# Cross-attention with scores turned to keys on the rows, in units of two query heads, and x loaded once

## The edit

The attention is restructured, and the loads with it. Scores come with keys on the rows, so no probabilities are transposed; the products are plain fp32 with 32 contraction rows, in two halves of two row tiles each. A unit is now (j, pair, b): two query heads of each of four K/V heads, 8 units in place of 16. VectorE takes for each 32x32 block the maximum over the keys with a transposing reduction, TensorE transposes these maxima, four small VectorE operations spread the negated maximum as a high and a low part over a masked matrix, and TensorE adds it into the scores in PSUM by a product with ones. One exponential of 128x1024 follows; the sums of the probabilities are a second product, with ones, beside the one with V, and the division is made on the output (`inverse`, `y_norm`). Queries and keys need no high and low parts. x is loaded once, behind most of the K/V inputs; the biases and the scale come as one array behind it, not as three broadcast loads at the start. The output projection is cut into eight parts of four steps, each added to x. The factor -4 goes onto the last weights, on ScalarE. The order lists are rewritten.

```diff
 LOADS = (
-    ("x", 0), ("raw", 0), ("raw", 1), ("raw", 2), ("raw", 3), ("raw", 4), ("x", 1), ("raw", 5), ("raw", 6),
...
+    ("raw", 0), ("raw", 1), ("raw", 2), ("raw", 3), ("raw", 4), ("raw", 5), ("raw", 6), ("x", 0), ("raw", 7),
+    ("raw", 8), ("const", 0), ("x", 1), ("raw", 9), ("raw", 10), ("raw", 11), ("raw", 12), ("raw", 13),
...
 DVE_STEPS = (
...
+    ("v_out", 0), ("x_norm", 1), ("v_out", 1), ("xt_out", 1, 0), ("xt_out", 1, 1), ("split_lo", 11),
+    ("split_lo", 13), ("split_lo", 14), ("make_scale",), ("key_max", 0), ("key_max", 1), ("spread_max", 0),
...
 PE_STEPS = (
...
+    ("kv_chunk", 6), ("transpose_x", 0, 0), ("transpose_x", 0, 1), ("kv_chunk", 7), ("transpose_x", 1, 0),
+    ("transpose_x", 1, 1), ("q_head", 0, 0, 8), ("q_head", 1, 0, 8), ("q_head", 2, 0, 8), ("q_head", 3, 0, 2),
...
+    ("scores", 4, 0), ("attend", 3), ("scores", 4, 1), ("scores", 5, 0), ("scores", 5, 1),
+    ("project", 0, 2, 4), ("turn_max", 4), ("project", 1, 0, 3), ("add_max", 4), ("project", 1, 3, 4),
+    ("project", 2, 0, 1), ("attend", 4), ("scores", 6, 0), ("turn_max", 5), ("project", 2, 1, 3),
...
-            act.dma_start(bqk_s[:, :], bqk).then_inc(const_loaded, 16)
-            act.dma_start(bv_s[:, :], bv.partition_broadcast(P)).then_inc(const_loaded, 16)
-            act.dma_start(scale_s[:, :], ffn_scale.partition_broadcast(P)).then_inc(const_loaded, 16)
...
+            def exps(n):
+                act.wait_ge(max_added, n + 1)
+                if n >= 2:
+                    act.wait_ge(pv_done, n - 1)
+                act.activation(pt[n % 2][:, :, :], scores_of(n), ACT.Exp,
+                               scale=SOFTMAX_SCALE).then_inc(exp_done, 1)
...
+            def key_max(n):
...
+                dve.tensor_reduce(block_max[:, :, HI, :], scores_of(n).rearrange("p u (c s) -> p u c s", s=HD),
+                                  AX, ALU.max, apply_transpose=True).then_inc(block_max_found, 1)
+                dve.wait_ge(block_max_found, n + 1)
+                dve.tensor_copy(block_max[:, :, LO, :], block_max[:, :, HI, :]).then_inc(block_max_ready, 1)
+
+            def spread_max(n):
...
+                turned = bank_y[n % 2][0:MR, 1, 0:P]
+                dve.tensor_reduce(neg_max[:, :], turned.rearrange("p (a r) -> p r a", a=U4), AX, ALU.max,
+                                  negate=True).then_inc(neg_max_ready, 1)
+                dve.wait_ge(neg_max_ready, n + 1)
+                dve.tensor_copy(neg_hi[:, :], neg_max[:, :]).then_inc(neg_hi_ready, 1)
+                dve.wait_ge(neg_hi_ready, n + 1)
+                dve.scalar_tensor_tensor(out=neg_part[:, :], in0=neg_hi[:, :].bitcast(F32), scalar=low_row[:, 0:1],
+                                         in1=neg_max[:, :], op0=ALU.mult, op1=ALU.add).then_inc(neg_part_ready, 1)
+                dve.wait_ge(neg_part_ready, n + 1)
...
+                dve.tensor_tensor(mx[:, :].rearrange("p (c r) -> p c r", c=C8),
+                                  neg_part[:, :].unsqueeze(1).broadcast_to([MR, C8, HD]),
+                                  mask[:, :].unsqueeze(2).broadcast_to([MR, C8, HD]), ALU.mult).then_inc(mx_ready, 1)
+
+            def inverse(n):
+
+                dve.wait_ge(pv_done, n + 1)
+                dve.tensor_reduce(total[:, :], bank_y[n % 2][:, 1, :].rearrange("p (c s) -> p c s", s=HD), AX, ALU.max,
+                                  apply_transpose=True).then_inc(total_ready, 1)
+                dve.wait_ge(total_ready, n + 1)
+                dve.reciprocal(inv_total[:, :], total[:, :]).then_inc(inv_total_ready, 1)
+                dve.wait_ge(inv_total_ready, n + 1)
+                dve.transpose(inv[:, :].rearrange("p (c s) -> p c s", s=HD),
+                              inv_total[:, :].unsqueeze(2).broadcast_to([P, C8, HD])).then_inc(inv_ready, 1)
...
+            def scores(n, half):
...
+                if half == 0:
+                    pe.wait_ge(q_ready, j * G + 2 * pair + 2)
...
+                        pe.wait_ge(exp_done, n - 1)
                 else:
-                    pe.wait_ge(q_moved, g + 1)
+                    pe.wait_ge(qk_half_done, n + 1)
+                for u in (half, 2 + half):
+                    rows = slice(u * HD, (u + 1) * HD)
+                    last = pe.matmul(scores_of(n)[:, u, :], kt[rows, j, b * P:(b + 1) * P],
+                                     q_s[rows, j, 2 * pair:2 * pair + 2, b * P:(b + 1) * P],
+                                     start=half == 0, stop=half == 1, skip_group_check=True)
+                last.then_inc(qk_done if half else qk_half_done, 1)
...
+            def add_max(n):
+                pe.wait_ge(mx_ready, n + 1)
+
+                for h in range(2):
+                    for bank in range(2):
+                        rows = slice(bank * HD, (bank + 1) * HD)
+                        last = pe.matmul(scores_of(n)[:, 2 * bank + h, :], ones_k[rows, h, :], mx[rows, :],
+                                         start=False, stop=True, skip_group_check=True)
+                last.then_inc(max_added, 1)
...
+                for u in range(U4):
+                    last = pe.matmul(bank_y[n % 2][u * HD:(u + 1) * HD, 1, :], ones_v[:, :],
+                                     pt[n % 2][:, u, :], start=True, stop=True)
                 last.then_inc(pv_done, 1)
```

More of the change, by code:

```diff
@@ L33 @@
 KVX = TOK + 2 * KV
-AHEAD = 3
-RAW = 6
-PR = 4
 KB = 1024
-WQ_PAIRS = KC // 2
 KVX_CUT = TOK + KV
[L43 to L56, removed]
+RAW_CHUNKS = (
+    [("kvx", 0, 0, KVX_CUT), ("kvx", 0, KVX_CUT, KVX)] + [("kvx", k, 0, KVX) for k in range(1, KC)]
+    + [("wq", m) for m in range(J * G)] + [("wo", m) for m in range(J * G)]
+)
+C_WQ = RAW_CHUNKS.index(("wq", 0))
 C_WO = RAW_CHUNKS.index(("wo", 0))
-GROUPS = tuple((b, j) for j in range(J) for b in range(NB))
-UNITS = tuple((b, j, g) for b, j in GROUPS for g in range(G))
+RAW = 7
+WQN = 3
+UNITS = tuple((j, pair, b) for j in range(J) for pair in range(G // 2) for b in range(NB))
 N_UNIT = len(UNITS)
+UQ = 2 * P
+PARTS = tuple((b, j, h) for j in range(J) for b in range(NB) for h in range(2))
 FFN_COLS = (((0, HALF), (HALF, D)), ((0, HALF), (HALF, D - P), (D - P, D)))
@@ L152 @@
[L152 to L162, removed]
+    ("kv_chunk", 0), ("kv_chunk", 1), ("kv_chunk", 2), ("kv_chunk", 3), ("kv_chunk", 4), ("kv_chunk", 5),
+    ("kv_chunk", 6), ("transpose_x", 0, 0), ("transpose_x", 0, 1), ("kv_chunk", 7), ("transpose_x", 1, 0),
@@ L163, in attention_ffn @@
+    ("ffn", 1, 1, 0, 8), ("ffn", 1, 2, 0, 8),
+)
+LO_BY_POOL = tuple(step[1] for step in POOL_STEPS if step[0] == "split_lo")
+YLO_BY_POOL = tuple(step[1] for step in POOL_STEPS if step[0] == "y_lo")
+def attention_ffn(nc, kvx, x, wq, const, wo, bo, ffn_w, out):
     base = (nc.sbuf_base + 31) // 32 * 32
     R_KVX = base
[L167 to L172, removed]
@@ L173, in attention_ffn @@
-    R_PT = R_X + 8 * KB
-    R_RAW = R_PT + 8 * KB
-    R_END = R_RAW + RAW * 4 * KB
+    R_WQ = R_KVX + 64 * KB
+    R_RAW = R_WQ + WQN * 8 * KB
+    R_XT = R_RAW + RAW * 4 * KB
+    R_Q = R_XT + 16 * KB
+    R_Y = R_Q + 8 * KB
+    R_KT = R_Y + 16 * KB
+    R_X = R_KT + 2 * KB
+    R_XN = R_X + 8 * KB
+    R_PT = R_XN + 8 * KB
+    R_END = R_PT + 8 * KB
     def at(name, shape, dtype, offset):
@@ L190, in attention_ffn @@
     kvx_s = at("kvx_s", [P, KC, 2, KVX], F32R, R_KVX)
-    wq_s = [at(f"wq_s{j}", [P, WQ_PAIRS, 2, 2, G * P], F32R, r) for j, r in enumerate((R_WQ0, R_WQ1))]
+    wo_s = at("wo_s", [P, J * G, 2, D], F32R, R_KVX)
+    wq_s = [at(f"wq_s{i}", [P, 2, KC, P], F32R, R_WQ + i * 8 * KB) for i in range(WQN)]
+    ffn_s = at("ffn_s", [P, KC, D], F16, R_WQ)
+    raw = [at(f"raw{i}", [P, D], F32, R_RAW + i * 4 * KB) for i in range(RAW)]
     xt = at("xt", [P, KC, 2, TOK], F32R, R_XT)
-    qy = at("qy", [P, J, G, 2, TOK], F32R, R_QY)
@@ new lines, in attention_ffn @@
+    kt = at("kt", [P, J, TOK], F32, R_KT)
+    x_s = [at(f"x_s{b}", [P, D], F32, R_X + b * 4 * KB) for b in range(NB)]
+    xn = [at(f"xn{b}", [P, D], F32, R_XN + b * 4 * KB) for b in range(NB)]
+    pt = [at(f"pt{i}", [P, U4, UQ], F32, R_PT + i * 4 * KB) for i in range(2)]
+    bo_s = buf("bo_s", [P, D], F32)
+    mx = buf("mx", [MR, UQ], F32R)
+    inv = buf("inv", [P, UQ], F32)
+    yn = [buf(f"yn{i}", [P, UQ], F32) for i in range(2)]
+    v_s = buf("v_s", [P, NB, KV], F32)
+    const_s = buf("const_s", [P, J * G + J + KV + 1], F32)
@@ new lines, in attention_ffn @@
+    ident = buf("ident", [P, P], F32)
+    ones_k = buf("ones_k", [MR, 2, P], F32R)
+    ones_v = buf("ones_v", [P, HD], F32)
+    mask = buf("mask", [MR, C8], F32)
+    low_row = buf("low_row", [MR, 1], F32)
+    inhibit = buf("inhibit", [P, 1], F32)
+    minus_half = buf("minus_half", [P, 1], F32)
+    scale_d = buf("scale_d", [P, 1], F32)
+    st = buf("st", [P, 2, 6], F32)
+    mv = [buf(f"mv{i}", [P, 2], F32) for i in range(2)]
+    ve = buf("ve", [P, 1], F32)
+    rstd = [buf(f"rstd{i}", [P, 1], F32) for i in range(2)]
@@ new lines, in attention_ffn @@
```

(209 more changed lines are left out.)

610 lines of the change are left out of this document (239 added, 371 removed), and 3 rows, old and new, of the table DVE_STEPS.

## The program it belongs to

```python
# x, ctx: (16, 128, 1024) f32; 32 query heads, 8 K/V heads (4 query heads to each), head size 32
Q = layernorm(x) @ Wq + bq          # 1024 -> 1024
K = ctx @ Wk + bk;  V = ctx @ Wv + bv   # 1024 -> 256
w = softmax(Q K^T / sqrt(32))       # (16, 32, 128, 128)
x = x + (w V) @ Wo + bo
n = layernorm(x)
x = x + scale * concat(n[..., :819], -4 * n[..., 819:]) @ kernel   # 1024 -> 1024, entries 0 or 1
```

## The kernel as it stood

| what | value |
|---|---|
| median time of the kernel before | 124.76 us |
| profiled execution: span of the slowest core (core 7) | 121.0 us |
| busy PE / DVE / ACT / POOL | 107.2 / 80.2 / 63.4 / 56.1 us |
| exponentials (64 of 128x128) with reading their sums | 22.7 + 14.9 us on ScalarE |
| dividing the probabilities (16 of 128x512) | 17.6 us on GpSimd |
| row maxima (16 of 128x512) | 10.8 us on VectorE, 680 ns each |
| moving low parts of queries to other rows | 7.3 us on VectorE |
| transposes of probabilities on TensorE (64) | 10.2 us busy |
| bytes read from HBM | 15.34 MB |

### Profiler output for the unedited kernel

How to read it: one execution, slowest core, us unless ns; L and a number is a source line. 1 busy time by engine, 2 the same in 40 slices (tenths; PEclk the granted TensorE clock), 3 DMA queues, 4 the chain that set the end, 5 groups by cost and what they waited for, 6 DMA issues and landing times.

```text
span 121.0 us, 1914 instructions; the slowest of 8 cores (115.8 to 121.0 us)
## 1 busy us (share of the span) xinstructions
PE 107.2 (89%) x672; PEld 87.8 (73%) x672; DVE 80.2 (66%) x135; ACT 63.4 (52%) x187; POOL 56.1 (46%) x56
## 2 busy tenths in 40 slices
PE   4913799999999949999799849999999999999991
PEld 4913699999999848997778646895885767546461
DVE  0043575878999996989999985945225777634332
ACT  2103525879997929989899870999110103003000
POOL 7602046587745502496435949589920550030000
PEclk9995557999999999999999977999999999999999
DMA  2847999999868538006499880000000000000422
GB/s 61 183 94 249 346 327 338 326 287 282 291 157 291 191 119 326 5 0 249 139 395 262 203 317 0 3 0 0 5 0 0 0 3 5 0 0 0 173 87 87
DMA packets 6521, 17.56 MB, mean 145 GB/s; under 512 B 880, under 2 KB 1392, under 8 KB 6512
## 3 DMA queue, kind: packets, MB, share of 16 engines
q1 hardware_dynamic: 5040, 15.21, 38.5%
q0 software_dynamic: 1040, 2.10, 5.8%
q10 hardware_dynamic: 432, 0.14, 1.0%
HBM read 15.34 MB, written 1.05 MB: 135 GB/s over the span
## 4 chain that ended last, share of the span: by engine, by line
PE 50%; DVE 22%; issue 9%; DMA 9%; ACT 6%; SPq 1%; POOL 1%; DVEq 0%; POOLq 0%
PE bank L851 13%; PE bank L882 11%; DMA kvx_raw<-kvx 9%; DVE qy L613 5%; PE bank L723 4%; PE bank L755 4%; PE bank L817 4%; PE bank L734 3%; PE bank L804 3%; PE bank L797 3%; DVE xn L658 2%; DVE nb L619 2%; DVE wq_s L549 2%; DVE kpk L591 2%; PE bank L748 2%
## 5 line engine op out<-in xcount | busy, mean ns | idle before, releaser
L414 POOL TENSOR_TENSOR pr<-pr,rsum 128x512 f32<-128x512 f32 x16 | 17.6, 1103 | 17.9 <-DVE rsum L626 17.9
L755 PE MATMUL bank<-xt,wq_s 128*128 128x256 f32 x192 | 25.5, 285 | 0.0
L499 ACT ACTIVATE pr<-bank,nb 128x128 f32<-128x128 f32 x64 | 22.7, 393 | 3.5 <-DVE nb L619 3.5
L755 PEld LDWEIGHTS bank<-xt,wq_s 128*128 128x128 f32 x192 | 24.2, 191 | 0.4
L851 PE MATMUL bank<-wo_a,qy 128*128 128x512 f32 x72 | 19.2, 401 | 0.0
L851 PEld LDWEIGHTS bank<-wo_a,qy 128*128 128x128 f32 x72 | 12.8, 188 | 3.9 <-issue 1.7
L499 ACT ACTIVATION_READ_ACCUMULATOR pr<-bank,nb 128x1 f32 x64 | 14.9, 233 | 0.0
L882 PE MATMUL bank<-ffn_s,xnt 128*128 128x512 f16 (+2 forms) x80 | 14.4, 337 | 0.0
L723 PE MATMUL bank<-kvx_s 128*128 128x256 f32 x48 | 9.3, 339 | 5.0 <-DVE kvx_s L549 5.0
L463 ACT ACTIVATE kvx_s<-kvx_raw 128x768 fp32r<-128x768 f32 (+2 forms) x9 | 7.0, 772 | 12.8 <-DMA kvx_raw<-kvx 12.8
L723 PEld LDWEIGHTS bank<-kvx_s 128*128 128x128 f32 x48 | 7.9, 237 | 5.8 <-DVE kvx_s L549 5.8
(11 more groups left out here) (67 smaller groups left out, 179.8 us busy)
## 6 DMA issues: line engine op xcount, KB each, us to landing
raw<-wq SPq DMA_DIRECT2D x8, 512.0 KB, 14.1
raw<-wo SPq DMA_DIRECT2D x8, 512.0 KB, 5.3
kvx_raw<-kvx SPq DMA_DIRECT2D x7, 384.0 KB, 11.0
ffn_s<-ffn_w POOLq DMA_DIRECT2D x1, 2048.0 KB, 10.1
x_raw<-x SPq DMA_DIRECT2D x2, 512.0 KB, 8.6
x<-x SPq DMA_DIRECT2D x2, 512.0 KB, 5.8
out<-x SPq DMA_DIRECT2D x3, 256.0 KB, 2.1
bo_s<-bo SPq DMA_DIRECT2D x1, 512.0 KB, 4.7
```

The source lines that it names most:

```text
L414: pool.tensor_tensor(pr[n % PR][:, :, :], pr[n % PR][:, :, :], rsum[n % 2][:, :].unsqueeze(2).broadcast_to([P, U4, P]), ALU.mult).then_inc ...
L499: last = act.activation(pr[n % PR][:, u, :], score[n % AHEAD][:, u * P:(u + 1) * P], ACT.Exp, bias=nb[n % AHEAD][:, u:u + 1], accum_out=su ...
L755: last = pe.matmul(q_bank[j][g][:, 0:TOK], wq_s[j][:, k // 2, w_part, k % 2, g * P:(g + 1) * P], xt[:, k, x_part, :], start=k == 0 and (w_ ...
```

## On the chip

Slower: a run takes 11.6% more time than it did.

The kernel after the change takes 139.03 us (median of 4 runs, 137.87 to 139.59), against 124.62 us of the kernel before in its runs beside it: a ratio of 1.116, with a 95% interval of 1.107 to 1.126. It is 14.4 us slower.

What follows compares the result with a forecast made beforehand. TensorE was taken to set the time from the first K/V chunk on, with VectorE nearly as full in the attention; gains of 1.5 + 3.6 less 1.8 us of new waits gave 124.8 - 3.3 = 121.5 us, range 116 to 127.

Steps and rivals of the forecast that it cites:

- TensorE's work in the attention is the same, 20 to 21 us for 20.5: TensorE in the attention: scores, transposes and V products of 20.5 us go; new products, scores, maximum additions and transposes cost 20 to 21.
- The first K/V chunk lands 3 to 5 us sooner: Loads at the start: the first K/V chunk, 10.6 us on its way behind x and beside broadcast loads, lands 3 to 5 us sooner.
- Most of that is lost again, because x lands last and its second norm stands behind a V copy; 1.5 us remain: Start: half or more of the earlier K/V landing is lost as query projections wait for x; some 1.5 us remain.
- The stalls of 1.67 and 1.89 us for moved query parts go: TensorE's stalls of 1.67 and 1.89 us for low parts of the queries go, a gain of 3.6 us together.
- New waits of TensorE in the attention cost 1.5 to 2 us net: Attention: about ten dependent VectorE passes per unit and two score buffers, not three, cost TensorE 1.5 to 2 us net.
- The way to the other side: Attention from the third unit: uncovered chain costs TensorE 1.5 us more in six units, 9 us against 5.1 gained: 128.7; slower 0.27.
- some 5 us of VectorE on a unit: Attention: each unit passes VectorE about ten times, each step waiting for the one before, some 5 us of VectorE each.

## Looking back

### Why the prediction was wrong

The forecast was 121.5 us, in a range of 116 to 127; the kernel takes 139.0 us.

**The main cause** is one that the prediction did not have: GpSimd's wide subtractions and additions hold up VectorE's operations on SBUF. A GpSimd subtraction of 128x1024 takes 2.4 us. In the trace, a VectorE copy, cast or normalisation from SBUF to SBUF, or an operation with two inputs in SBUF, that came to run beside one stood still until it was over. The change put a row of such operations, each of 32 to 256 elements per partition and each waiting for the one before, onto the path of every unit, and GpSimd's long instructions right beside them. With all wide GpSimd work left out (13 low parts and the addition of bo) the kernel took 121.6 us, 17.4 less than the kernel after and 2.0 less than the kernel before beside it. With the 13 subtractions running but nobody reading their results it took 139.1 us. With five more of them, whose results nobody used, it took 147.7 us.

The Trainium skill states this on its page "SBUF — State Buffer", section "Who interferes with whom": VectorE and GpSimd share one pair of SBUF ports, taken as an exclusive lock for a whole instruction, by VectorE's copies, casts and tensor-scalar operations in a two-port mode, and by its operations with two SBUF inputs against a GpSimd one that reads SBUF. The traces agree: a cast of 0.17 us took up to 2.38, an operation on two SBUF tiles of 0.24 us took 2.27, while reductions from PSUM kept their 0.27 and 1.24 us. In one place a trace goes further than one instruction: with GpSimd's work cut into pieces of 128 columns, a copy stood for 8.49 us and ended only after the last of a row of pieces of 0.41 us each.

The steps of the prediction, one by one:

- *TensorE's work in the attention is the same, 20 to 21 us for 20.5.* Mis-sized, by some 3 us: about 23.5 us. The fp32 scores of a unit took 1.26 us where 1.0 was put.
- *The first K/V chunk lands 3 to 5 us sooner.* Right: the first K/V matmul starts at 6.16 us, not 10.97, 4.8 us sooner. But the 10.6 us that the prediction read as the way of the first chunk belong to the second: they end at 12.70, and the matmuls behind them start at 14.61, as the rows of TensorE in the kernel before, behind this list, show.
- *Most of that is lost again, because x lands last and its second norm stands behind a V copy; 1.5 us remain.* Right only without the contention: with wide GpSimd work left out the query projections begin at 27.54 us, 1.6 us before the 29.13 of the kernel before. In the kernel after the two norms took 2.32 and 2.68 us in place of 0.81, and the query projections begin at 30.38, 1.25 us later than before.
- *The stalls of 1.67 and 1.89 us for moved query parts go.* They went with the moves. Part of them was contention already: in the kernel before, the four casts that TensorE stood waiting for in the stall of 1.89 us took 2.54 us beside GpSimd work, where four take 1.15 when free.
- *New waits of TensorE in the attention cost 1.5 to 2 us net.* This is the step that failed: it had no term for VectorE standing still beside GpSimd. The trace after shows 7.5 us of waits for `mx`, the spread maxima, and 2.8 for the block maxima, 10.3 in all. Without wide GpSimd work the same two are 0.8 and 1.6 us, 2.4 in all, near the forecast.
- *The way to the other side: a chain too long for the projection steps that should cover it, 128.7 us.* The place was right, the cause and the size were not: with the chain as it is but no wide GpSimd work beside it, TensorE's waits for it were 2.4 us.

```profile
10.97 1.65 PE L723 MATMUL bank<-kvx_s 128*128 128x256 f32 x6 [4.33 <-DVE kvx_s L549]
...
14.61 1.65 PE L723 MATMUL bank<-kvx_s 128*128 128x256 f32 x6 [0.71 <-DVE kvx_s L549]
```

That the kernel without wide GpSimd work took 121.6 us, beside a forecast of 121.5, is in part luck: it leaves work out, and TensorE's work was mis-sized by some 3 us.

The waits cost more than their own length. From the first query projection to the first transpose after the attention the kernel after needs 30.38 to 116.64 = 86.3 us, the one without wide GpSimd work 27.54 to 100.65 = 73.1 us. Of the 13.2 us between them 10.3 - 2.4 = 7.9 are waits of TensorE; the other 5.3 are TensorE at work for longer (75.8 us busy in place of 70.6, for the same work). The timeline of TensorE after shows how that goes:

```profile
30.38 5.49 PE L653 MATMUL bank_a<-xt,wq_s 128*128 128x256 f32 x24 [1.41 <-DVE xt L481]
...
38.89 3.04 PE L653 MATMUL bank_a<-xt,wq_s 128*128 128x256 f32 x24
...
67.43 0.80 PE L695 MATMUL s_all<-mx,ones_k 32*128 32x256 f32 x4 [3.94 <-DVE mx L514]
68.15 2.93 PE L653 MATMUL bank_b<-xt,wq_s 128*128 128x256 f32 x12
```

The same 24 matmuls take 5.49 us right after the stalls of the start and 3.04 us later; 12 take 2.93 us after the wait of 3.94. The granted clock was 0.50, the level of 1.2 GHz, from 30.4 to 34.0 us, behind waits of 3.24 and 1.41 us, and 1.00, that of 2.4 GHz, from 38 to 40 us; it was 0.50 again from 67.4 to 71.0, right behind the wait of 3.94, and from 88 to 90, soon after one of 2.70. Each of the three longest waits is thus followed by a stretch of matmuls at up to twice their time.

That the two engines contend could have been seen before: in the kernel before, one cast of 32x256 took 1905 ns with a median of 286, beside a GpSimd subtraction of 2.52 us that began at 35.01 us. The prediction put some 5 us of VectorE on a unit and asked only whether VectorE's sum and chain would fit.

What stays open: the runs without low parts or bo compute something else, so no run here is a full kernel free of the contention; giving that work to VectorE or ScalarE was not tried. The kernel before was not run without its wide GpSimd work either, so its 2.0 us behind the kernel without that work do not say which attention is the better one free of contention. Its trace has the same kind of long operations, a norm of 2.87 us whose twin took 0.71 among them. Over four groups (casts of queries and keys, the norm, low parts of the query weights) they add up to some 8 us above the shortest times, an estimate, against the 15.3 after.

### What to carry to other kernels

Before a chain of small VectorE operations is put on the critical path, look at what GpSimd runs at that time: a chain of three operations of 0.2 to 0.4 us each became 6.3 us beside 2.4 us GpSimd instructions. Cutting all of GpSimd's wide work into pieces of 128 columns did not help: the kernel took 140.6 us in place of 139.0. In a profile, compare the smallest and the largest time of one group; a mean of 704 ns for a cast of 32 elements is a wait counted as work. Work that nothing waits for is not free if it makes the operations of the critical chain stand still: five GpSimd subtractions of 128x1024 that nobody read cost 8.7 us.
